# A reordered change to the gate and up projections, and a down projection whose first groups take half-tile and adapter sums one operation at a time

### Which function is being tuned?

```python
x  = x + (x @ W.T + b + (x @ (2 * mask - 1)) * coeff)       # x: (8, 256, 1024), mask: (8, 1024, 1024)
gate = x @ W_gate.T + 0.5 * (x @ A_gate[i].T) @ B_gate[i].T # W_gate, W_up: (2752, 1024)
up   = x @ W_up.T   + 0.5 * (x @ A_up[i].T)   @ B_up[i].T   # 16 adapters of rank 16, i chosen per batch
act  = silu(gate) * up
x  = x + act @ W_down.T + 0.5 * (act @ A_down[i].T) @ B_down[i].T
```

### What does the change do?

Three things change. At the change from the first tile to the second, the forms of t4 move from before the second tile to behind its p6 (they come last in the order of forms), the adapter sums of half 1 move from ahead of the copy of p1 to behind it, and the adapter weights (lora_b) of f = 1 behind the copy of p5; that copy now waits for two t4 tiles being made, and no longer for all four being formed. On PE "r" of half 1 moves from behind p7 to before p7, so the first result of half 1 comes before the evictions of p7; that result now waits for the last form of t4. In the first down groups the half tile's multiply moves from before the add of p5 to behind it, its high part from the event of p1 to that of p6, its low part from that of p5 to that of p3. The adapter sums of the down projection, two operations in one event before, go one to an event, over three groups in place of two.

```diff
-T_DOWN_AT = {(hp, u): (hp - 1, step) for hp in (1, 2)
-             for u, step in (("p5", "low"), ("p3", "sum"), ("p7", "hi"), ("p4", "ready"))}
+T_DOWN_AT = {(1, "p5"): ("low", 0), (1, "p6"): ("sum", 0, 0), (1, "p7"): ("sum", 0, 1), (1, "p4"): ("hi", 0),
+             (2, "p5"): ("ready", 0, 0), (2, "p3"): ("ready", 0, 1),
+             (2, "p2"): ("low", 1), (2, "p4"): ("sum", 1, 0), (3, "p5"): ("sum", 1, 1), (3, "p3"): ("hi", 1),
+             (3, "p2"): ("ready", 1, 0), (3, "p4"): ("ready", 1, 1)}
...
-LATER = [(name, k) for name in ("b12", "b22", "t1", "t2", "t4", "t3") for k in range(KQ)]
-MADE = [(name, k) for k in range(KQ) for name in ("t3", "t2", "t1")] + [("t4", k) for k in range(KQ)]
+LATER = [(name, k) for name in ("b12", "b22", "t1", "t2", "t3", "t4") for k in range(KQ)]
+MADE = [(name, k) for k in range(KQ) for name in ("t3", "t2", "t1")] + [("t4", k) for k in (2, 3, 0, 1)]
...
-            ("ta", 0, 7): a_part(1, 2) + [("lora_b", 0), ("t sum", 0), ("make", 3)] + forms("t1", 2)
+            ("ta", 0, 7): a_part(1, 2) + [("t sum", 0), ("make", 3)] + forms("t1", 2)
                           + [("t own", 0), ("t high", 0), ("t low", 0)] + forms("t1", 3),
             ("ta", 1, 1): a_part(1, 4) + forms("t2", 0, 1, 2, 3),
-            ("ta", 1, 3): a_part(1, 6),
-            ("h", 1, 5): [("make4", 0), ("make4", 1)] + forms("t4", 0),
+            ("ta", 1, 3): a_part(1, 6) + [("lora_b", 0)],
+            ("h", 1, 5): [("make4", 2), ("make4", 3)],
             ("r", 0): [("result", 0)],
-            ("h", 1, 6): [("make4", 2), ("make4", 3)] + forms("t4", 1, 2, 3),
-            ("ta", 1, 7): [("t sum", 1)] + forms("t3", 0) + [("t own", 1)],
-            ("g", 1, "p1"): [("t high", 1), ("t low", 1)] + forms("t3", 1, 2) + [("lora_b", 1)] + forms("t3", 3),
+            ("ta", 1, 7): [("t sum", 1)] + forms("t3", 0),
+            ("g", 1, "p1"): [("t own", 1), ("t high", 1), ("t low", 1)] + forms("t3", 1),
+            ("g", 1, "p5"): [("lora_b", 1)] + forms("t3", 2, 3),
+            ("g", 1, "p6"): [("make4", 0), ("make4", 1)] + forms("t4", 0, 1, 2, 3),
             ("r", 1): [("result", 1), ("t neg",)]}
...
-        order += [("g", s, 1, u) for u in PRODUCTS[:5]] + [("r", s, 1), ("g", s, 1, "p2"), ("td", s, 0), ("g", s, 1, "p4")]
+        order += [("g", s, 1, u) for u in PRODUCTS[:4]] + [("r", s, 1)] + [("g", s, 1, u) for u in ("p7", "p2")]
+        order += [("td", s, 0), ("g", s, 1, "p4")]
...
             def first_result(s, half):    # on ACT, and likewise on DVE
-                act.wait_ge(form_l, form_count(s, *(("t3", KQ - 1) if half else ("t1", 1))))
+                act.wait_ge(form_l, form_count(s, *(("t4", KQ - 1) if half else ("t1", 1))))
...
                 elif u == "p5":               # ACT's evict
-                        act.wait_ge(form_l, form_count(s, "t4", KQ - 1))
+                        act.wait_ge(form_t, made_count(s, "t4", KQ - 1))
...
-                if key[0] == "d" and key[2:] == (0, 0, "p1"):    # ACT
+                if key[0] == "d" and key[2:] == (0, 0, "p6"):
                     half_tile_hi(key[1], 1)
...
-                if key[0] == "d" and key[2:] == (0, 0, "p1"):    # DVE
+                if key[0] == "d" and key[2:] == (0, 0, "p5"):
                     half_tile(key[1], 1)
-                if key[0] == "d" and key[2:] == (0, 0, "p5"):
+                if key[0] == "d" and key[2:] == (0, 0, "p3"):
                     half_tile_lo(key[1], 1)
...
-            def t_down_sum(s, half):
+            def t_down_sum(s, half, b):
                 n = HALVES * s + half
                 dve.wait_ge(td_low, 2 * (n + 1))
-                for b in range(2):
-                    r, cols = 2 * DR * b, slice(b * S, (b + 1) * S)
-                    nc.vector.scalar_tensor_tensor(
+                r, cols = 2 * DR * b, slice(b * S, (b + 1) * S)
+                nc.vector.scalar_tensor_tensor(
...
+            def t_down_pick(s, half):
+                n = HALVES * s + half
                 dve.wait_ge(td_sum, 2 * (n + 1))
                 nc.vector.tensor_scalar(td_w[0:DR, 0, :], td_w[0:DR, 1, :], pick[:, 0:1], None, ALU.mult
                                         ).then_inc(td_pick, 1)
...
-            def t_down_ready(s, half):
+            def t_down_ready(s, half, i):
...
-                for r in (HALF, HALF + DR):
-                    nc.vector.scalar_tensor_tensor(
+                r = HALF + i * DR
+                nc.vector.scalar_tensor_tensor(
```

More of the change, by code:

```diff
@@ L365, in silu_count, with a_count @@
         def silu_count(s, f, half):
-            turn = {(0, 1): 3, (1, 1): 2}.get((f, half), 2 * f + (1 + half if f in (0, PAIRS) else 2 - half))
-            return s * (PAIRS * 2 + 2) + turn
-        a_count = silu_count
+            if f < 2 and half:
+                return s * (PAIRS * 2 + 2) + 3 - f
+            return a_count(s, f, half)
+        def a_count(s, f, half):
+            return s * (PAIRS * 2 + 2) + 2 * f + (1 + half if f in (0, PAIRS) else 2 - half)
         def d_count(s, seg, hp, u):
@@ L1088, in _ @@
                 if key[0] == "d" and key[2] == 0 and key[3:] in T_DOWN_AT:
-                    half, step = T_DOWN_AT[key[3:]]
+                    step, *args = T_DOWN_AT[key[3:]]
                     if step == "low":
-                        t_down_low(key[1], half)
+                        t_down_low(key[1], *args)
                     elif step == "hi":
-                        t_down_hi(key[1], half)
+                        t_down_hi(key[1], *args)
                 if key[0] == "d" and key[2] == SEGS - 1:
@@ L1249, in first_result @@
                 if half:
-                    dve.wait_ge(form_l, form_count(s, "t3", KQ - 1))
+                    dve.wait_ge(form_l, form_count(s, "t4", KQ - 1))
                 dve.wait_ge(pe_done, done["r", s, half])
@@ L1258, in first_result @@
                     operand_lo((s, 0, "t1"), t_sum[:, :])
-            def t_down_sum(s, half):
+            def t_down_sum(s, half, b):
                 n = HALVES * s + half
                 dve.wait_ge(td_low, 2 * (n + 1))
-                for b in range(2):
-                    r, cols = 2 * DR * b, slice(b * S, (b + 1) * S)
-                    nc.vector.scalar_tensor_tensor(
-                        out=td_w[0:DR, 1, cols], in0=ps[6 + half][r:r + DR, cols], scalar=LORA_SCALE,
-                        in1=td_w[r:r + DR, 0, cols], op0=ALU.mult, op1=ALU.add).then_inc(td_sum, 1)
+                r, cols = 2 * DR * b, slice(b * S, (b + 1) * S)
+                nc.vector.scalar_tensor_tensor(
+                    out=td_w[0:DR, 1, cols], in0=ps[6 + half][r:r + DR, cols], scalar=LORA_SCALE,
+                    in1=td_w[r:r + DR, 0, cols], op0=ALU.mult, op1=ALU.add).then_inc(td_sum, 1)
+            def t_down_pick(s, half):
+                n = HALVES * s + half
                 dve.wait_ge(td_sum, 2 * (n + 1))
@@ L1275, in t_down_ready @@
                 dve.wait_ge(td_hi, n + 1)
-                for r in (HALF, HALF + DR):
-                    nc.vector.scalar_tensor_tensor(
-                        out=act_t[r:r + DR, half * N:(half + 1) * N], in0=td_h[:, :], scalar=pick[:, 1:2],
-                        in1=td_w[0:DR, 0, :], op0=ALU.mult, op1=ALU.add).then_inc(td_ready, 1)
+                r = HALF + i * DR
+                nc.vector.scalar_tensor_tensor(
+                    out=act_t[r:r + DR, half * N:(half + 1) * N], in0=td_h[:, :], scalar=pick[:, 1:2],
+                    in1=td_w[0:DR, 0, :], op0=ALU.mult, op1=ALU.add).then_inc(td_ready, 1)
             def evict(key):
@@ L1457, in _ @@
                 if key[0] == "d" and key[2] == 0 and key[3:] in T_DOWN_AT:
-                    half, step = T_DOWN_AT[key[3:]]
+                    step, *args = T_DOWN_AT[key[3:]]
                     if step == "sum":
-                        t_down_sum(key[1], half)
+                        t_down_sum(key[1], *args)
+                    elif step == "hi":
+                        t_down_pick(key[1], *args)
                     elif step == "ready":
-                        t_down_ready(key[1], half)
+                        t_down_ready(key[1], *args)
         @block.tensor
```

### What did one profiled run look like?

How to read it: one execution, slowest core, us unless ns; L and a number is a source line. 1 busy time by engine, 2 the same in 40 slices (tenths; PEclk the granted TensorE clock), 3 DMA queues, 4 the chain that set the end, 5 groups by cost and what they waited for, 6 DMA issues and landing times.

```text
span 1592.4 us, 23426 instructions
## 1 busy us (share of the span) xinstructions
PE 1549.6 (97%) x7550; PEld 1305.7 (82%) x7550; DVE 1221.5 (77%) x2136; ACT 804.6 (51%) x1478; POOL 427.1 (27%) x821
## 2 busy tenths in 40 slices
PE   6999998999999999999999979999999999999999
PEld 6999976888888888878888858888888888778887
DVE  8999877766677677688888886677767666788886
ACT  8999855444444444443334464444444444433332
POOL 0000133333333333253410024322313233543100
PEclk9999999999999999999999999999999999999999
DMA  9999853444444444698593625444444445996653
GB/s 373 373 365 368 300 176 114 145 151 146 144 144 156 155 156 155 231 358 268 174 374 111 238 70 174 138 140 139 155 144 149 136 155 181 340 340 208 223 195 118
DMA packets 141962, 325.66 MB, mean 205 GB/s; under 512 B 22417, under 2 KB 50321, under 8 KB 141841
## 3 DMA queue, kind: packets, MB, share of 16 engines
q0 software_dynamic: 61216, 176.21, 32.9%
q1 hardware_dynamic: 76016, 139.57, 25.9%
q10 hardware_dynamic: 4608, 8.39, 1.4%
HBM read 233.51 MB, written 90.18 MB: 203 GB/s over the span
## 4 chain that ended last, share of the span: by engine, by line
PE 86%; DVE 8%; issue 2%; ACT 2%; DMA 1%; SPq 1%; POOL 0%; DVEq 0%; POOLq 0%; ACTq 0%
PE ps L1474 58%; PE ps L1470 25%; PE ps L1612 3%; DVE m_raw L1110 1%; DVE m_lo L1107 1%; DVE acc L1110 1%; DVE lo L1107 1%; DVE op_b L1107 1%; DMA m_raw<-in_mask 1%; DVE raw L1107 1%; DVE fx L1107 0%; DMA b_in<-in_b_gu 0%; DMA x_scratch<-x_out 0%; SPq L504 0%; POOL b_in L644 0%
## 5 line engine op out<-in xcount | busy, mean ns | idle before, releaser
L1474 PE MATMUL ps<-op_b,hi 128*128 128x512 f32 x1616 | 501.6, 392 | 7.1 <-ACT p5c L779 3.7
L1107 DVE TENSOR_TENSOR lo<-raw,hi 128x512 fp32r<-128x512 f32 (+2 forms) x640 | 333.8, 531 | 132.7 <-ACT hi L779 130.7
L779 ACT ACTIVATE hi<-raw 128x512 fp32r<-128x512 f32 (+1 forms) x592 | 305.7, 520 | 222.3 <-PE ps L1474 185.5
L1474 PEld LDWEIGHTS ps<-op_b,hi 128*128 128x128 f32 x1616 | 305.2, 189 | 71.8 <-ACT p5c L779 4.7
L1474 PE MATMUL ps<-op_b,lo 128*128 128x512 f32 x808 | 317.0, 392 | 0.0
L1474 PE MATMUL ps<-op_d,hi 128*128 128x512 f32 x800 | 248.6, 392 | 8.5 <-DVE acc L1110 8.3
L1470 PE MATMUL ps<-op_b,hi 128*128 128x512 f32 x816 | 253.5, 392 | 0.0
L626 POOL DMA_DIRECT2D operand_scratch<-ot x140 | 75.3, 540 | 548.5 <-DVE ot L1107 534.6
L1110 DVE TENSOR_TENSOR acc<-acc,ps 128x512 f32<-128x512 f32 x248 | 170.0, 686 | 53.8 <-PE ps L1474 47.3
L1474 PEld LDWEIGHTS ps<-op_d,hi 128*128 128x128 f32 x800 | 147.9, 188 | 44.3 <-DVE acc L1110 13.9
L1470 PEld LDWEIGHTS ps<-op_b,hi 128*128 128x128 f32 x816 | 154.2, 189 | 31.3
(11 more groups left out here) (130 smaller groups left out, 2323.9 us busy)
## 6 DMA issues: line engine op xcount, KB each, us to landing
operand_scratch<-ot POOLq DMA_DIRECT2D x140, 512.0 KB, 3.9
op_d<-operand_scratch POOLq DMA_DIRECT2D x140, 512.0 KB, 10.6
raw<-in_wgu SPq DMA_DIRECT2D x168, 256.0 KB, 3.9
m_raw<-in_mask SPq DMA_DIRECT2D x64, 512.0 KB, 5.4
raw<-in_wd SPq DMA_DIRECT2D x160, 128.0 KB, 3.8
w_in<-in_w SPq DMA_DIRECT2D x32, 512.0 KB, 6.3
x_scratch<-x_out POOLq DMA_DIRECT2D x32, 256.0 KB, 4.5
acc<-x_scratch POOLq DMA_DIRECT2D x16, 512.0 KB, 6.6
```

The source lines that it names most:

```text
L779: return nc.scalar.activation(o, i, ACT.Copy)
L1107: return nc.vector.tensor_tensor(o, a, b, ALU.subtract)
L1474: return mm(dst, weight, v, start=False, stop=stop, skip_group_check=True)
```

### How long did it take before?

| | |
|---|---|
| time, median of 3 runs | 1599.0 us (1595.74 to 1599.19) |
| profiled execution: time, span | 1594.07 us, 1592.4 us |
| PE busy | 1549.6 us, 97% of the span, 7550 matmuls |
| DVE busy | 1221.5 us, 77% |
| ACT busy | 804.6 us, 51% |
| PE in the chain that ended last | 86% |
| granted PE clock over the span | 0.995 |

### What happened to the run time?

The kernel needs nearly the same time, 0.19% less.

| | before | after |
|---|---|---|
| time, median of 16 runs | 1597.38 us (1594.6 to 1600.34) | 1594.51 us (1592.06 to 1596.26) |
| ratio to before, 95% interval | | 0.9981 (0.9974 to 0.9989) |
| profiled execution: span | 1592.4 us | 1590.5 us |
| PE / DVE / ACT busy | 1549.6 / 1221.5 / 804.6 us | 1549.3 / 1221.5 / 803.5 us |
| granted PE clock over the span | 0.995 | 0.994 |

A forecast was written before the change was run, and what follows sets the result against it. PE was taken to bound the kernel nearly everywhere, so only its gaps could pay: 9 to 10 us at the change to gate and up plus 3.5 us in the down projection, 13 us in sum, giving 1586 us, range 1577 to 1596.

The forecast's parts named there:

- PE's gaps at the change to gate and up: Change to gate and up: three PE waits (2.47, 1.08, 2.20 us in block 0) and lowered clock cost some 9 us a block.
- the 18: Gaps and clock at the change to gate and up, both blocks together: 18 us, of which 9 to 10 us was expected back.
- The gaps for PE's waits on the copies of p1 and p5: Change to gate and up: ACT's copies move ahead of adapter sums and forms, so waits of 2.47 and 1.08 us nearly close.
- The third gap: PE's 2.20 us wait for the down adapter's first result closes only in part; moving p7's evictions behind that result helps.
- Down gives 3.5 us: Down projection: the 2.29 us wait at p5's add and some small ones go, 1.5 to 2 us a block, 3.5 together.
- The strongest other way named: Down adapter: t4 forms delay the first result, PE waits longer, 3 us a block, clock falls, 1603 us; slower given 0.08.

### Why was the prediction wrong?

The kernel went from 1597.38 to 1594.51 us, ratio 0.9981 (0.9974 to 0.9989), and 1586 us was forecast. The main cause: the change put the forming of t4, the operand tiles of the product p4 (two sums and four low parts on DVE, 3.9 us), into DVE's queue in front of the first result of half 1, and that result is what PE waits for at the adapter product of the down projection (the down adapter). With only this put back the kernel took 1584.12 us, ratio 0.9915 (0.9898 to 0.9931), 10.4 us less by the medians (the kernel before took 1597.38 us beside the one and 1598.25 us beside the other); DVE then needed 4.61 us in place of 8.40 from the last weight sum to the first result, and PE's wait for it fell from 4.33 to 0.53 us. With the first tile's adapter weights put back beforehand, the same step gave 6.6 us (1588.64 to 1582.03 us).

- **PE's gaps at the change to gate and up cost some 9 us a block, gaps and clock together.** This was a bound and not a price. With the t4 forms and the first tile's adapter weights put back, the two stretches (one a block, from the first product of the first tile to the first one of the third) took 125.0 us in place of 132.2, so 7.2 us of the 18 came back, and that with the waits for lw, the tiles of adapter weights (about 4 us a block), untouched.
- **The gaps for PE's waits on the copies of p1 and p5 nearly close.** They did: 2.47 and 1.08 us became none and 0.32 in block 0. The time did not follow. With only the first tile's adapter weights put back these gaps were none and 0.31 us, yet the kernel took 1588.64 us (0.9939, interval 0.9924 to 0.9955) against 1589.87 us (0.9951, 0.9937 to 0.9965) with the down part alone, that is the new down projection and nothing of the change to gate and up, since PE then waited 4.3 us at the down adapter. Closing the gap at p5 also hung on the move of t4: with t4 put back as well it was 2.04 and 1.50 us in the two blocks. With the t4 forms, the weights and the adapter product of half 1 put back, so that only the earlier copies and the new order of the adapter sums were left beside the down part, the kernel took 1588.94 us (0.9942, 0.9925 to 0.9958), which these runs cannot tell from the down part alone; in its block 1 the copies' waits were 1.9 us shorter and the wait at the down adapter 1.65 us longer (3.85 against 2.20), in block 0 they were 0.8 us shorter and the waits for lw 1.2 us longer.
- **The third gap, at the down adapter, closes in part, since p7's evictions (the work on its sum) move behind the first result.** This is the step that failed: the wait rose from 2.20 to 4.33 us. The evictions do count: with the adapter product of half 1 put back behind p7 the time rose by 6.9 us, from 1582.03 to 1588.94 us (0.9902 against 0.9942; both with t4 and the weights in their old places). But the prediction saw that the result now waits for all of t4 and set no time against it. On DVE the change took 3.3 us of p7's sum, product and next weights out of the way of the first result (256.71 to 260.04 us in the kernel before) and put 3.8 us of t4 into it (253.08 to 256.88 us in the kernel after). Counted from the first matmul of the stretch, the first result was ready after 60.35 us in place of 61.06 in block 0, and after 59.81 in place of 59.57 in block 1, while PE reached it 2.8 and 1.8 us earlier: what PE saved before it, it waited there. What stands behind the wait then took 7.3 and 7.4 us in place of 5.8 in both blocks, with 0.45 us of waiting for p7's sum, now behind the first result, and a granted clock of 0.61 and 0.60 in place of 0.71; so the stretches became longer. The prediction's rows gave DVE's busy share of the window, 22.4 of 31.5 us, which reads as slack; what counts is how much stands between the inputs and the result in that one queue. In the kernel after, DVE worked for 10 us with one stop of 0.16 us ahead of its addition for p3, and that addition began at 256.88 us, 5.9 us after p3's last matmul had ended (250.57 and 0.40 us). ACT sat idle for 1.58 us until it was done, and ran the silu of the first result only behind the one of that sum, at 258.71 us. The Trainium skill, "DVE: scalar operands, raw-bit mode, write accounting and state across instructions", section "5. Flops that outlive an instruction", calls DVE's queue one in-order queue; the trace agrees, with these 5.9 us.
- **Not in the sum at all: the first tile's adapter weights.** Their copy moved behind weight preparations on both engines: in block 0 PE was there at 228.6 us, ACT's copy ended at 230.5 us and DVE began its 0.68 us subtraction at 232.6 us. PE waited 4.69 and 4.65 us for it. What this costs depends on the gaps beside it: nothing when moved alone in the kernel before (0.9994, 0.9984 to 1.0003), about 2 us with t4 in its old place (1584.12 against 1582.03 us, intervals overlap), and 5.9 us by the medians in the changed kernel (1594.51 to 1588.64 us). A wait for lw of 2.1 us in each block lay hidden behind it.
- **Down gives 3.5 us.** The mechanism was right and the term too small: the down part alone took 1589.87 us, ratio 0.9951 (0.9937 to 0.9965), 7.7 us by the medians on that chip (1597.55 us before). In its trace the two down stretches are 5.4 us shorter, and the five waits of 4.1 us a block are two of 1.5 us in block 0 and three of 1.7 us in block 1; the first fell from 2.29 to 0.94 us. Another 1.0 us lies in the change to gate and up, whose code is the same there, and goes with the clock (below); the rest lies within the interval.
- **The strongest other way named was that the t4 forms stand before the first result.** That is what happened; it was taken for the unlikely case. Its price, 3 us a block, was too high: in the kernel after the two stretches grew by 0.76 and 1.91 us, weights included. Together with the weights it took the 7.8 us that the rest of the change to gate and up gives (1582.03 against 1589.87 us for the down part alone) and 4.6 us more (1594.51 against 1589.87 us). Without these two moves the rest of the change took 1582.03 us, 15.5 us under before (0.9902, 0.9887 to 0.9917).

### What carries over to other kernels?

Closing a gap of the busiest engine is worth only what the next wait leaves of it: before an operation is moved out of the way of one result, list what the in-order queue of its own engine then does between the inputs and the result that the busiest engine needs next, and add those durations; the share of busy time over a window does not show them. A long new wait in a trace is not its own price: 4.7 us a block cost nothing in one order, about 2 us in another and near 6 in a third, because other waits shrank beside it, so compare the length of the stretch between two fixed matmuls, and the timed runs.

### What did the runs show of the hardware?

A wait can cost more than its length, because of the clock that it may leave behind. After the wait of 4.33 us at the down adapter the kernel after ran that adapter's four matmuls in 2.05 us; in block 0 of the kernel with t4 and the weights put back, where PE does not wait there, the same four take 1.08 us:

```profile
259.87 1.08 PE L1623 MATMUL ps<-ot,lw 128*128 128x512 f32 x4
```

Then, up to 267 us, pairs of matmuls took 1.05 us in place of 0.62. The granted clock was 0.50 from 265.66 to 266.94 us and 1.00 from 267.60 to 269 us, the lower of the two levels, 1.2 GHz, and the upper, 2.4 (PE's timeline, kernel after):

```profile
265.66 1.05 PE L1485 MATMUL ps<-op_b,hi 128*128 128x512 f32 x2
266.52 0.63 PE L1485 MATMUL ps<-op_b,lo 128*128 128x512 f32 x1
266.94 0.81 PE L1485 MATMUL ps<-op_b,hi 128*128 128x512 f32 x2
267.60 0.40 PE L1485 MATMUL ps<-op_b,lo 128*128 128x512 f32 x1
267.83 0.62 PE L1485 MATMUL ps<-op_b,hi 128*128 128x512 f32 x2
```

The Trainium skill, "TensorE: Matmul & The Clock Gate", section "Wait — 56ns, not 53.3ns?", gives 426.7 and 215.7 ns from start to start for back-to-back matmuls of 512 columns at the two levels. At the lower one the trace agrees: three matmuls took 1.28 us from start to start (265.66 to 266.94), 427 ns each. At the upper one it shows more, 230 ns (267.60 to 267.83), and here the measurement decides.

The length of the wait alone does not settle what it leaves behind. After waits of 2.2 us at the same place the four matmuls took 1.77 and 2.05 us in the two blocks of the kernel before, and 1.17 us in block 0 of the kernel with the down part alone, with a granted clock of 1.00 from 262 to 267 us.

So the clock differs between runs of the same code with nearly the same waits. The first line is the change of block 0 in the kernel before, the second the same code in the kernel with the down part alone:

```profile
201.26:268.12 66.86, 57.94 (x227) 45.12 (x226) 50.99 (x86) 37.87 (x73) 19.66 (x38) 0.92 0.46 146
```

```profile
201.58:267.45 65.87, 56.26 (x227) 43.96 (x226) 51.00 (x86) 37.80 (x73) 19.65 (x38) 0.95 0.45 141
```

At 0.92 the stretch took 1 us longer than at 0.95, although its waits come to 8.9 us and those of the other to 9.5. Differences of a microsecond in one stretch of one trace are of that size, and only the timed runs tell more.
